# Ten bursts of extra mask products in TensorE's list, in the first quarter of an eight-core kernel

**Trace summary.** The page is one execution under the profiler, slowest core; times in us unless marked ns, Lnnn a source line. Parts: engine busy times, 40 slices in busy tenths (PEclk is TensorE's granted clock), DMA queues, the critical chain, the costliest instruction groups (busy, mean ns, idle before and its releaser), DMA issues. The chain is left out here.

```text
span 235.4 us, 4326 instructions; the slowest of 8 cores (231.3 to 235.4 us)
## 1 busy us (share of the span) xinstructions
PE 198.5 (84%) x1456; PEld 184.1 (78%) x1456; DVE 164.3 (70%) x475; ACT 169.6 (72%) x489; POOL 112.1 (48%) x154
## 2 busy tenths in 40 slices
PE   0267868869999999999999999999999797878850
PEld 0266768749998899999989999999999695857640
DVE  3824697979799787868947727287722895498991
ACT  3147559996885949999998899979795727443443
POOL 4236758286900022274324676252367447555452
PEclk9999999999999999999999999999999999799995
DMA  5999921947065830000000000000000000000013
GB/s 159 262 336 335 310 118 40 209 103 176 13 138 138 196 73 0 0 3 0 3 3 0 3 0 0 3 0 1 3 0 3 0 0 1 3 0 0 0 44 134
DMA packets 8485, 16.52 MB, mean 70 GB/s; under 512 B 1296, under 2 KB 3600, under 8 KB 7952
## 3 DMA queue, kind: packets, MB, share of 16 engines
q1 hardware_dynamic: 8464, 16.26, 24.8%
HBM read 8.92 MB, written 1.05 MB: 42 GB/s over the span
## 5 line engine op out<-in xcount | busy, mean ns | idle before, releaser
L463 POOL TENSOR_TENSOR hT_lo<-he,hT_hi 128x512 fp32r<-128x512 f32 x16 | 20.5, 1289 | 23.7 <-ACT hT_hi L662 23.7
L406 POOL TENSOR_TENSOR n_ve<-n_mv,eps_t 128x2 f32<-128x2 f32 x20 | 4.4, 220 | 46.9 <-DVE n_mv L853 46.8
L600 ACT ACTIVATE sm<-ps,s1neg 128x128 f32<-128x128 f32 x64 | 22.7, 379 | 2.3 <-DVE s1neg L906 2.3
L987 DVE SCALAR_TENSOR_TENSOR he<-he,ps 128x512 f32<-128x512 f32 x16 | 10.9, 684 | 10.9 <-ACT he L517 10.7
L271 PE MATMUL ps<-w_lo,hT_hi 128*128 128x258 f32 x64 | 18.4, 288 | 0.0
L271 PE MATMUL ps<-hT_lo,w_hi 128*128 128x256 f32 x64 | 18.4, 287 | 0.0
L273 PE MATMUL ps<-w_hi,hT_hi 128*128 128x258 f32 x64 | 18.1, 283 | 0.0
L272 PE MATMUL ps<-w_hi,hT_lo 128*128 128x258 f32 x64 | 18.1, 282 | 0.0
L273 PE MATMUL ps<-hT_hi,w_hi 128*128 128x256 f32 x64 | 17.9, 280 | 0.0
L272 PE MATMUL ps<-hT_hi,w_lo 128*128 128x256 f32 x64 | 17.8, 279 | 0.0
L271 PE MATMUL ps<-val_lo,pT_hi 128*128 128x128 f32 x64 | 17.6, 275 | 0.2 <-DVE pT_lo L834 0.2
(11 more groups left out here) (240 smaller groups left out, 853.8 us busy)
## 6 DMA issues: line engine op xcount, KB each, us to landing
stacks<-kq SPq DMA_DIRECT2D x48, 128.0 KB, 2.4
xt<-in_x_t SPq DMA_DIRECT2D x4, 256.0 KB, 6.9
xn<-in_x_n SPq DMA_DIRECT2D x4, 256.0 KB, 10.1
raw_Wqkvo<-in_weights SPq DMA_DIRECT2D x1, 1024.0 KB, 10.7
att_h<-in_att_rows SPq DMA_DIRECT2D x2, 512.0 KB, 12.1
raw_Wh<-in_weights SPq DMA_DIRECT2D x1, 1024.0 KB, 16.1
raw_Wout<-in_weights SPq DMA_DIRECT2D x1, 1024.0 KB, 18.4
raw_W<-in_weights SPq DMA_DIRECT2D x1, 1024.0 KB, 19.9
```

The costliest lines, as they stand in the source:

```text
L406: nc.gpsimd.tensor_tensor(ve, var, eps_t[:], ALU.add).then_inc(S[n + "_rs"], 1)
L463: nc.gpsimd.tensor_tensor(g.hT[1][:, h], g.he[:, h % 2].rearrange("p (c n) -> p c n", c=C), f(g.hT[0][:, h]), ALU.subtract).then_inc(S["h_ ...
L600: last = nc.scalar.activation(g.sm[:, r], g.bank(u % 2, slice(r * P, (r + 1) * P)), ACT.Exp, bias=g.s1neg[:, u % 2, r:r + 1], accum_out=g. ...
L987: V.scalar_tensor_tensor(g.he[:, h % 2], g.he[:, h % 2], -1.0, g.bank(h % 2), ALU.add, ALU.max).then_inc(S["h_f"], 1)
```

**Timings so far.**

- median of 3 runs: 237.1 us (236.81 to 238.02)
- profiled execution, its own time: 237.15 us
- its span on the slowest core (core 5): 235.4 us
- spans of the 8 cores: 231.3 to 235.4 us
- TensorE busy on core 5: 198.5 us (84%)
- ScalarE, VectorE busy: 169.6 us (72%), 164.3 us (70%)

**Task.**

```python
x = _layernorm(x + _L0_gnn_ref(x, adj, ...))   # graph attention, one head
x = _layernorm(x + _L1_gnn_ref(x, adj, ...))   # multi-head attention, 8 heads of 32, masked by adj
x = _layernorm(x + _L2_gnn_ref(x, adj, ...))   # graph attention, 4 heads, output layer, feed-forward
x = _layernorm(x + _L3_gnn_ref(x, adj, ...))   # message passing
```

**Modification.** Ten bursts are put into TensorE's list, 38 products in all by the lists: ka.0 (8), kb.0 (3), kj.1 (4), km.0 (3), kc.0 (4), km.1 (3), kb.2 (3), kd.3 (4), km.2 (3), kn.2 (3). Each product multiplies 256 columns of the bf16 mask by the identity into one of the pair's two banks, and neither waits for a semaphore nor raises one. The bank's next real product starts it anew, so nothing reads what a burst writes. The order of the other stages is as before.

```diff
     "PE": """
-        wh_0.0 wh_1.0 wh_0.1 g0a.0 wh_1.1 pt0.0 g0a.1 av0.0 pt0.1 wh_0.2 av0.1 x1T.0 wh_1.2 q.0 k.0 g0a.2 x1T.1 wh_0.3 v.0
-        wh_1.3 q.1 pt0.2 g0a.3 av0.2 v.1 pt0.3 k.1 s0.0 s1.0 x1T.2 av0.3 p0.0 q.2 o0.0 k.2 s2.0
+        wh_0.0 wh_1.0 wh_0.1 g0a.0 wh_1.1 ka.0 pt0.0 g0a.1 kb.0 av0.0 kj.1 pt0.1 wh_0.2 av0.1 km.0 x1T.0 wh_1.2 kc.0 q.0
+        k.0 g0a.2 km.1 x1T.1 wh_0.3 v.0 wh_1.3 q.1 pt0.2 g0a.3 kb.2 av0.2 v.1 pt0.3 k.1 kd.3 s0.0 s1.0 km.2 x1T.2 av0.3
+        p0.0 kn.2 q.2 o0.0 k.2 s2.0
...
+            def stream(bank, count):
+
+                def fn(g):
+                    for _ in range(count):
+                        T_.matmul(g.bank(bank, slice(0, G * P)), ident_b[:], mask_r[:, 0:G].rearrange("p r n -> p (r n)"), start=True, stop=True)
+                return fn
+
...
+                "ka": stream(1, 8), "kb": stream(0, 3), "kj": stream(1, 4), "km": stream(1, 3), "kc": stream(0, 4), "kd": stream(0, 4), "kn": stream(0, 3)})
```

More of the change, by code:

```diff
@@ L89 @@
     "PE": """
-        wh_0.0 wh_1.0 wh_0.1 g0a.0 wh_1.1 pt0.0 g0a.1 av0.0 pt0.1 wh_0.2 av0.1 x1T.0 wh_1.2 q.0 k.0 g0a.2 x1T.1 wh_0.3 v.0
[L91 to L99, removed]
+        wh_0.0 wh_1.0 wh_0.1 g0a.0 wh_1.1 ka.0 pt0.0 g0a.1 kb.0 av0.0 kj.1 pt0.1 wh_0.2 av0.1 km.0 x1T.0 wh_1.2 kc.0 q.0 k.0 g0a.2 km.1 x1T.1 wh_0.3 v.0 wh_1.3 q.1 pt0.2 g0a.3 kb.2 av0.2 v.1 pt0.3 k.1 kd.3 s0.0 s1.0 km.2 x1T.2 av0.3 p0.0 kn.2 q.2 o0.0 k.2 s2.0 p1.0 v.2 s0.1 o1.0 p2.0 s3.0 p0.1 s1.1 x1T.3 o2.0 o0.1 p3.0 q.3 k.3 s2.1 p1.1 o3.0 v.3 s0.2 s1.2 o1.1 oT.0 p0.2 s3.1 p2.1 wo.0 p1.2 o0.2 p3.1 o2.1 o1.2 s0.3 o3.1 s2.2 x2T.0 oT.1 s3.2 s1.3 p0.3 er.0 wo.1 p2.2 g2a0.0 g2a1.0 o0.3 p1.3 o2.2 x2T.1 p3.2 o1.3 er.1 s2.3 o3.2 g2d0.0 g2a0.1 oT.2 g2d1.0 s3.3 p2.3 g2a1.1 gx0.0 wo.2 g2d0.1 gx1.0 o2.3 g2d1.1 hT0.0 hT1.0 gx0.1 x2T.2 p3.3 hT2.0 gx1.1 o3.3 er.2 oT.3 hT3.0 hT0.1 wo.3 hT1.1 g2a0.2 g2a1.2 hT2.1 hT3.1 wh3_0.0 x2T.3 wh3_1.0 er.3 g2d0.2 g2d1.2 g3a.0 g2a0.3 g2a1.3 wh3_0.1 gx0.2 pt3.0 g2d0.3 wh3_1.1 gx1.2 g2d1.3 g3a.1 av3.0 hT0.2 hT1.2 pt3.1 gx0.3 av3.1 o3T.0 hT2.2 gx1.3 f1.0 o3T.1 hT3.2 hT0.3 hT1.3 f1.1 hT2.3 wh3_0.2 wh3_1.2 hT3.3 g3a.2 f2.0 pt3.2 f2.1 av3.2 wh3_0.3 wh3_1.3 o3T.2 g3a.3 f1.2 x3T.0 pt3.3 av3.3 f2.2 o3T.3 x3T.1 mm0.0 f1.3 mm1.0 f2.3 x3T.2 mm0.1 am.0 mm1.1 mm0.2 mm1.2 x3T.3 am.1 am.2 mm0.3 mm1.3 am.3""",
 }
@@ L1351, in _ @@
                 "wh3_0": wh3_(0), "wh3_1": wh3_(1), "g3a": g3a, "pt3": pt3, "av3": av3, "o3T": oT_, "f1": f1, "f2": f2,
-                "x3T": x3T, "mm0": mm(0), "mm1": mm(1), "am": am})
+                "x3T": x3T, "mm0": mm(0), "mm1": mm(1), "am": am,
+                "ka": stream(1, 8), "kb": stream(0, 3), "kj": stream(1, 4), "km": stream(1, 3), "kc": stream(0, 4), "kd": stream(0, 4), "kn": stream(0, 3)})
 def kernel(**inputs):
```

**After the run.** The kernel now needs 1.5% more time.

With the ten bursts the kernel takes 241.34 us (median of 4 runs, 239.56 to 241.64), the kernel before 237.38 us; the ratio is 1.0151, 95% interval 1.0094 to 1.0208. The prediction was 235.6 us with a range of 233.9 to 237.4. Medians are over all runs of a kernel, while ratios and intervals leave out the slow executions, nearly all of about 254 us with the granted clock of one die at 0.8 to 0.9.

A forecast was written before the change was run, and what follows sets the result against it. Bound by a chain through TensorE, ScalarE and VectorE with TensorE at half rate, then by TensorE from 54 us. The second av0 arriving 1.5 us earlier gives 237.1 - 1.5, 235.6 us with little lost; range 233.9 to 237.4.

The forecast's parts named there:

- That TensorE ran at half its rate early, and the bursts would raise it: Before about 28.5 us TensorE products start 0.21 us apart; filling its gaps with mask products brings 0.12 us sooner.
- a rise at 20 to 22 us: TensorE's clock, working almost without a break from 15 us, goes from 1.2 to 2.4 GHz at about that time.
- That the second weighted sum (av0) reaches VectorE 1.5 us earlier: Arrival at 28.10 us moves forward: about 0.8 us from earlier first av0 and softmax, 0.7 us from second av0 itself.
- That VectorE is then busy without a gap, and q and k, the copies of q and k by DMA (stacks) and the scores move with it: VectorE works without idling to 36 us, so q, k, the stack copies issued from 38.66 us and the scores come earlier.
- That about 1.5 us would be gained: Whole kernel: the earlier arrival at VectorE carries through to the total, 237.1 - 1.5 giving 235.6 us with little lost.
- the losses of 0.1 to 0.4 us that it named: Part of the gain goes to waits on ScalarE and DMA and to bursts overrunning their gaps, that much each.
- The way named for a slower result: Clock low until 25 us or later, bursts delay pt0 and av0 by 0.3 and 0.45 us: 238.3 us; slower, chance 0.12.

**Why the prediction was wrong.**

**The cause of the slowdown.** Streaming mask products into TensorE's gaps, in ten bursts, brought the work ahead of the first pair's q and k forward, but twelve small weight products that VectorE does ahead of and between the evictions of q and k could not come forward with it: they wait on a semaphore that also counts a load they do not read, and it lands at 27.6 to 29.3 us (27.1 to 29.7 us before the change). So on some cores they slid under a 4.6 us GpSimd subtraction, and one product of 0.42 us was held for 4.75 us with k's eviction behind it. The three cores on which this happened took 237.3 to 239.7 us, the five others 230.6 to 233.5 us, and the slowest core is the time. With the bursts kept and only that load given a semaphore of its own the kernel takes 235.14 us, 0.83% less than the kernel before instead of 1.5% more. With no burst and four of the products moved later in VectorE's list it takes 243.22 us, with a product of 4.74 or 4.75 us on every core.

**That TensorE ran at half its rate early, and the bursts would raise it: right in what came of it, but on most cores the bursts did not bring the rise.** The forecast was a rise at 20 to 22 us. The distance between products fell from 0.21 to 0.12 us at 14.4 to 16.5 us on six cores, ahead of their first burst, and inside that burst, at 18.2 and 19.6 us, on the two others; on none did it go back before 38 us. The kernel before was read from its slowest core alone, where the rate rose only at about 28 us. On six of its eight cores it had risen at 13 to 17.3 us, fallen back by 19 to 21 us, and risen again at 26 to 30 us. Timeline of TensorE, kernel before, core 1:

```profile
15.12 0.29 PE L273 MATMUL ps<-w_hi,xT_hi 128*128 128x258 f32 x1
15.24 0.29 PE L271 MATMUL ps<-w_lo,xT_hi 128*128 128x258 f32 x1
...
20.73 0.41 PE L272 MATMUL ps<-wh_hi,p_lo 128*128 128x256 f32 x1
20.95 0.41 PE L273 MATMUL ps<-wh_hi,p_hi 128*128 128x256 f32 x1
```

Ahead of 20.7 us this core's TensorE had sat idle 2.77 us, up to its first transposes at 18.55 us. On such cores the bursts keep a rate rather than bring it.

**That the second weighted sum (av0) reaches VectorE 1.5 us earlier: of the right size, between 0.9 and 2.2 us.** On the core read, then the latest, VectorE took it up at 28.10 us; after the change the latest core did so at 25.85 us. The median of the cores went from 25.8 to 24.9 us.

**That VectorE is then busy without a gap, and q and k, the copies of q and k by DMA (stacks) and the scores move with it: this step failed.** It took the list that was full in the old timing for one that is full in any. Moved forward, VectorE met the load's landing (idle 0.17 to 1.05 us on seven of eight cores) and lost its lead on GpSimd. The margin can be read off: the first product must start about 2.4 us ahead of a 1.3 us GpSimd subtraction, since eight products start 0.35 us apart. Where the lead was 2.48 to 2.88 us (five cores) the eighth got away; where it was 1.88 to 2.34 us (three cores) the seventh or eighth was held 1.5 us, all later products slipped, and one of the last met the 4.6 us subtraction. The kernel before had 2.9 to 3.3 us on every core, and its twelfth product began 0.6 us ahead of the long subtraction. Timeline of the kernel before, core 5 (first and twelfth product, and the two subtractions):

```profile
31.07 0.41 DVE L738 CUSTOM_DVE_ANT_0 scrap<-raw_Wh,att_h 128x256 f32<-128x256 f32 x1
...
34.10 1.27 POOL L419 TENSOR_TENSOR xT_lo<-xt,xT_hi 128x512 fp32r<-128x512 f32 x1 [2.22 <-ACT xT_hi L558]
...
36.28 0.41 DVE L738 CUSTOM_DVE_ANT_0 scrap<-raw_Wh,att_h 128x256 f32<-128x256 f32 x1
...
36.89 4.59 POOL L399 TENSOR_TENSOR w_lo<-raw_Wh,w_hi 128x2048 fp32r<-128x2048 f32 x1 [1.17 <-ACT w_hi L511]
```

**That about 1.5 us would be gained: it is, once the collision is gone.** With that load's own semaphore in both, the kernel takes 235.14 us with the bursts and 236.66 us without, and a core's mean span is 231.9 against 233.4 us. The way there fits: in the profiled executions the median core issues its stack copies at 35.6 against 36.3 us. That the size equals the forecast's is partly luck. The sum was worked out on a core whose rate rose late, as on two of eight, and it left out the losses of 0.1 to 0.4 us that it named.

**The way named for a slower result did not happen.** It had the clock stay low until 25 us or later and the bursts push real work back; the clock rose early, and the loss came from another engine. The half rate did return on the three late cores, as a consequence: on the slowest one TensorE idled 4.71 us, then ran 0.21 us between products from 40.3 to about 46 us. Between the fastest and the slowest core of that execution lie 9.1 us (239.7 - 230.6). Matched instruction by instruction, VectorE of the slowest is 0.3 us behind at 20 to 30 us, 4.8 after the hold, 6.2 at 50, 7.7 from 80 and 8.9 from 210 us. Each step after the hold goes with a stretch at half rate on that core (granted clock 0.50 from 40 to 45 us, 0.66 from 80 to 85 and from 205 to 210 us). So the hold makes 4.5 of the 9.1 us, and the stretch at half rate right behind it 1.4 us. The last step, 1.2 us, also came on two cores without a long hold and is not the collision's; whether the one at 80 us is stays open.

The Trainium skill, page "SBUF — State Buffer", section "Who interferes with whom", says that a VectorE instruction with two SBUF inputs contends with a GpSimd instruction that reads SBUF. Its section "SBUF: two separate sides" says that the one which starts first keeps the shared ports for its whole instruction. The traces agree: with four products moved later in the list a product that reads `raw_Wh` and the attention rows, both in SBUF, took 4.74 us, begun 0.08 us after the start of a subtraction of 4.54 us. On a core of the changed kernel without a long hold the eviction of k, with one input in PSUM, kept its 0.88 us under the same subtraction. A shared tensor is not needed: the subtraction that held a product 1.5 us reads none of the product's inputs.

**What to carry to other kernels.**

Before something is moved forward, look up what the stage behind it is gated by that does not move, a load's landing above all, and what its instructions would run beside once they come at another time relative to the other engines. VectorE products of two SBUF tensors do not belong next to a long GpSimd instruction; a margin of half a microsecond, 2.9 us of lead where 2.4 are needed, was no protection on eight cores. And give every load a semaphore of its own: a count over three loads makes the first user wait for the last, which cost nothing here until the change brought that user forward.

**What the runs showed of the hardware.**

- A held VectorE product waits for the GpSimd instruction that is running, and then gets its turn: with the subtraction in four pieces of about 1.25 us, three products of 0.42 us took 1.47 to 1.50 us each, one per piece, and the four pieces took 5.51 us where they took 5.00 us undisturbed.
- The granted clock of a slice is not enough to see a TensorE at half rate early in the execution: the slices of the kernel before show full clock on its slowest core while products start 0.21 us apart up to 28 us. The distance between starts shows it. On cores where the rate had risen once and fallen back, the clock does show it (0.50 from 20 to 24 us on core 4 of that kernel).
- Cores of one execution differ in when that rate rises (13 to 28 us before the change), so a single core's timeline is a poor guide to the other seven.
